# Moving half of a top-k list search out of a norm stage and into the mixture behind it, with the mixture's first gathers spread over the norm's turns

**Profiler page.** The page is one execution under the profiler, slowest core; times in us unless marked ns, Lnnn a source line. Parts: engine busy times, 40 slices in busy tenths (PEclk is TensorE's granted clock), DMA queues, the critical chain, the costliest instruction groups (busy, mean ns, idle before and its releaser), DMA issues. The chain is left out here.

```text
span 1785.8 us, 43098 instructions
## 1 busy us (share of the span) xinstructions
PE 1554.3 (87%) x13365; PEld 1244.8 (70%) x13366; DVE 909.9 (51%) x2816; ACT 766.4 (43%) x1490; POOL 720.6 (40%) x1082
## 2 busy tenths in 40 slices
PE   8678998999647649999999969999999982999999
PEld 5468988998646627887778745556555551999998
DVE  3781134023358853555555547777777773333333
ACT  7665400620055423333333226667666751444443
POOL 0351500230044367766666521655555565111111
PEclk9757999999865569999999989999999995999999
DMA  6331298259786621111111020111111112333333
GB/s 163 110 104 50 76 238 250 85 136 238 234 240 194 184 75 52 53 46 47 46 45 46 9 113 25 38 38 45 41 41 35 46 39 73 98 103 102 101 103 95
DMA packets 178262, 171.98 MB, mean 96 GB/s; under 512 B 34522, under 2 KB 164300, under 8 KB 176616
## 3 DMA queue, kind: packets, MB, share of 16 engines
q1 hardware_dynamic: 162584, 136.96, 26.9%
q0 software_dynamic: 15552, 33.33, 6.2%
HBM read 117.28 MB, written 52.93 MB: 95 GB/s over the span
## 5 line engine op out<-in xcount | busy, mean ns | idle before, releaser
L895 POOL DMA_INDIRECT xs_f<-xn_dram,rows x240 | 228.3, 951 | 113.7 <-issue 67.5
L1821 ACT ACTIVATE hid_i<-p_ui,b1e 128x256 f32<-128x256 f32 x280 | 117.6, 471 | 177.2 <-PE p_ui L1774 175.5
L1559 DVE TENSOR_TENSOR probs_g<-p_sc,decay 126x1008 f32<-126x1008 f32 x128 | 153.7, 1201 | 63.3 <-PE p_sc L1326 62.2
L476 PE MATMUL p_c<-x_buf,toep 126*126 126x128 f32 x768 | 159.6, 290 | 21.9 <-DMA toep<-filt_dram 19.3
L1515 POOL DMA_INDIRECT xs_dram<-xs,idx x128 | 128.9, 1007 | 84.6 <-DVE idx L1627 45.0
L529 DVE TENSOR_TENSOR x_buf<-p_c,x_buf 126x512 f32<-126x512 f32 x64 | 44.3, 692 | 214.8 <-PE p_c L477 214.8
L477 PE MATMUL p_c<-x_buf,toep 126*126 126x128 f32 x768 | 149.9, 277 | 0.0
L492 ACT ACTIVATE x_buf<-p_p 126x512 f32<-126x512 f32 x128 | 79.0, 617 | 153.1 <-PE p_p L455 153.1
L1020 ACT ACTIVATE hid<-p,b 128x512 f32<-128x512 f32 x128 | 88.0, 687 | 127.3 <-PE p L951 126.3
L476 PEld LDWEIGHTS p_c<-x_buf,toep 126*126 126x126 f32 x768 | 117.3, 193 | 32.2 <-issue 22.2
L1785 PE MATMUL p_yi<-w,hid_i 128*128 x1120 | 138.3, 277 | 0.5
(11 more groups left out here) (233 smaller groups left out, 3048.9 us busy)
## 6 DMA issues: line engine op xcount, KB each, us to landing
toep<-filt_dram SPq DMA_DIRECT2D x192, 248.1 KB
xs_i<-xs_dram SPq DMA_DIRECT2D x70, 128.0 KB, 2.0
h_i<-h_dram SPq DMA_DIRECT2D x70, 128.0 KB, 2.0
out<-res SPq DMA_DIRECT2D x70, 128.0 KB, 1.7
h_dram<-ht SPq DMA_DIRECT2D x32, 252.0 KB
att_dram<-x_buf POOLq DMA_DIRECT2D x4, 2016.0 KB, 11.3
h<-h_dram SPq DMA_DIRECT2D x16, 504.0 KB
att<-att_dram SPq DMA_DIRECT2D x64, 126.0 KB
```

The lines of the kernel that those rows point to most:

```text
L476: pe.matmul(to, near, x[:, o, :, p, ch * B:(ch + 1) * B], start=True, stop=False)
L895: pool.indirect_dma_start(xs[:, c % 2, b, :], None, xn_dram[:, :], bass.IndirectOffsetOnAxis(ap=rows[:, p, b * EP + c:b * EP + c + 1], axi ...
L1559: dve.tensor_tensor(probs[:, n % 2, :, :].rearrange("t (r p) x -> t r (p x)", p=2), p_s[0:HALF, :, 0:2 * HALF], decay[:, :, :].rearrange(" ...
L1821: m = act.activation(hid[:, u, c, :], p_u[u][c // 2][:, c % 2 * RB:(c % 2 + 1) * RB], ACT.Relu, bias=b1e[:, u, c:c + 1])
```

**Starting point.**

| what | value |
|---|---|
| three runs, us | 1779.06, 1779.67, 1786.36 (median 1779.67) |
| the profiled execution's own time, us | 1787.49 |
| its span, us | 1785.8 |
| PE, DVE, ACT, POOL busy over the span | 87%, 51%, 43%, 40% |
| 500 to 520 us (norm, no search yet): DVE busy, DMA share | 14.44 of 20 us, 0.88 |
| 590 to 600 us (norm, searching): DVE busy, DMA share | 9.49 of 10 us, 0.77 |
| 630 to 640 us (norm's end): PE, DVE, POOL busy | 1.37, 9.30, 7.56 of 10 us |
| 670 to 680 us (mixture's first group): PE, DVE, POOL busy | 9.26, 1.38, 7.40 of 10 us |
| 720 to 760 us (mixture's loop): PE, DVE, POOL busy | 40.00, 20.44, 29.39 of 40 us |

**Computes.**

```python
h = tok(x)                                   # 64 x 252 x 128
h = h + attn0(layernorm(h))                  # long convolutions
# ffn0, expert choice, k = 252 * 2 // 8 = 63
S = softmax(x @ Wg)                          # x = layernorm(h)
G, I = top_k(swapaxes(S, 1, 2), k)           # per sequence and expert
ex = take_along_axis(x[:, None], I[..., None], axis=2)
out = gelu(ex @ W1 + b1) @ W2 + b2
h = h + zeros_like(x).at[batch, I].add(G[..., None] * out)
h = h + attn1(layernorm(h))
h = h + ffn1(layernorm(h))                   # top-1 routing, sorted
```

**Patch.** The search of groups 0 and 1 (`EARLY = 2`) stays in the norm, two rounds a turn where there was one. Groups 2 and 3 are searched in the mixture's first group of steps: 4, 5, 5 and 2 rounds behind the outputs of steps 0 to 3; their picks are turned by TensorE in steps 2 and 3 and their tables written in steps 3 and 4. The lists' buffers outlive the norm, and each group's lists have their own buffer. The first 16 gathers are issued one a turn from turn 20, and read only the first four quads' rows, so they wait for these quads' stores alone.

```diff
+EARLY = 2
+def search_round(dve, ch, lists, g, r):
+    st, work, vals, ids, both_v, both_i = lists[:6]
+    left = st[:, g, :] if r == 0 else work[:, g % 2, :]
+    found = slice(8 * r, 8 * r + 8)
+    ch.link(dve.max(vals[:, g, found], left))
+    ch.link(dve.max_index(ids[:, g, found], vals[:, g, found], left))
+    if r < ROUNDS - 1:
+        ch.link(dve.match_replace(work[:, g % 2, :], vals[:, g, found], left, -1.0))
+        return None
+    ch.link(dve.memset(vals[:, g, TOPK:SLOTS], 0.0))
+    dve.tensor_copy(both_i[:, g % 2, :, :], ids[:, g, :].unsqueeze(1).to_broadcast([128, 2, SLOTS]))
+    return dve.tensor_copy(both_v[:, g % 2, :, :], vals[:, g, :].unsqueeze(1).to_broadcast([128, 2, SLOTS]))
...
 # attach_and_choose, TensorE
-            turns(((7, of_group(turn_probs)), (8 + ROUNDS, of_group(turn_picks)), (0, back), (1, logits)))
+            turns(((7, of_group(turn_probs)), (8 + ROUNDS // 2, of_early(turn_picks)), (0, back), (1, logits)))
 # attach_and_choose, GpSimd
-            turns(((0, rstd),))
-            pool.wait_ge(tables, 1)
...
-            for u in range(U):
-                pool.wait_ge(xn_out[u], 16 * (NQ // U))
...
+            def gather(m):
+                c, b = m // G, m % G
+                if m == 0:
+                    pool.wait_ge(tables, 1)
...
+                    for u in range(U):
+                        pool.wait_ge(xn_out[u], 16)
+                    apart(pool)
+                pool.indirect_dma_start(xs[:, c, b, :], None, xn_dram[0:G * L, :],
...
+            turns(((0, rstd), (QG + 8 + ROUNDS // 2, gathers)))
 # attach_and_choose, VectorE
-                  + tuple((8 + r, of_group(search(r))) for r in range(ROUNDS))
-                  + ((8 + ROUNDS, of_group(keep_picks)),))
+                  + tuple((8 + r // 2, of_early(search(r))) for r in range(ROUNDS))
+                  + ((8 + ROUNDS // 2, of_early(keep_picks)),))
 # mixture0
+        LATE = [(g, r) for g in range(EARLY, NBG) for r in range(ROUNDS)]
+        ROUNDS_AT = (0, 4, 9, 14, len(LATE))
+        PICKS_AT = (2, 3)
+        TABLES_AT = (3, 4)
 # mixture0, GpSimd, ahead of its loop
+            pool.wait_ge(tables, NBG - EARLY)
 # mixture0, TensorE
+            def turn_picks(n):
+                pe.wait_ge(picked, n + 1)
+                since(pe, tables, n)
+                for r, of in enumerate((both_i, both_v)):
+                    m = pe.transpose(p_o[:, r * 128:(r + 1) * 128], of[:, (n + EARLY) % 2, :, :].rearrange("p c s -> p (c s)"), ident[:, :])
+                m.then_inc(picks_t, 1)
...
                         turn(s + 1, (c + 1) % EP)
+                    if isinstance(s, int) and s in PICKS_AT:
+                        turn_picks(PICKS_AT.index(s))
 # mixture0, VectorE
+                    if not first and isinstance(s, int) and s in TABLES_AT:
+                        keep_picks(TABLES_AT.index(s))
...
                         keep_y(s - 1, i if c else i - 1, p if c else 1 - p, (c - 1) % EP)
+                    if first:
+                        if s in TABLES_AT:
+                            keep_picks(TABLES_AT.index(s))
+                        for n in range(ROUNDS_AT[c], ROUNDS_AT[c + 1]):
+                            search(n)
```

More of the change, by code:

```diff
@@ L60 @@
 WIDE = 64
+QG = 8
+BG = 2 * QG
+NBG = NQ // QG
+ROUNDS = SLOTS // 8
+EARLY = 2
 PASSES = F // WIDE
@@ L111, in staggered, with take_picks @@
         peeled(n)
+def search_round(dve, ch, lists, g, r):
[10 more added lines that the diff above has]
+    return dve.tensor_copy(both_v[:, g % 2, :, :], vals[:, g, :].unsqueeze(1).to_broadcast([128, 2, SLOTS]))
+def take_picks(dve, ch, picks, lists, g, p_v, p_i):
+    slot_token, slot_gate, slot_row = picks
+    first_row, rowf = lists[6:]
+    cols = slice(g * BG * EP, (g + 1) * BG * EP)
+    for p in range(2):
+        lanes = slice(p * SLOTS, (p + 1) * SLOTS)
+        dve.tensor_copy(slot_gate[lanes, cols], p_v[lanes, :].rearrange("s (n p) -> s p n", p=2)[:, p, :])
+        m = dve.tensor_copy(slot_token[lanes, cols], p_i[lanes, :].rearrange("s (n p) -> s p n", p=2)[:, p, :])
+    ch.link(m)
+    ch.link(dve.tensor_tensor(rowf[:, cols], slot_token[:, cols], first_row[:, cols], ALU.add))
+    return dve.tensor_copy(slot_row[:, cols], rowf[:, cols])
 class Tools:
@@ L537, in _, with attach_and_choose @@
                         m.then_inc(prod_done, 1)
-def attach_and_choose(nc, k, d, ident, h0_dram, att_dram, h, xn_dram, picks, weights0, first):
+def attach_and_choose(nc, k, d, ident, h0_dram, att_dram, h, xn_dram, picks, lists, weights0, first):
     ctx = ExitStack()
@@ L547, in attach_and_choose @@
         WL = 96
[L548 to L551, removed]
         G = 8
@@ L566, in attach_and_choose @@
         mx = k.sb(ctx, "mx", [HALF, 2, 2 * BG])
[L567 to L575, removed]
+        st, both_v, both_i, first_row = lists[0], lists[4], lists[5], lists[6]
+        slot_row = picks[2]
         rows, xs, xs_in = first
@@ L621, in take, with of_early @@
                 if n % QG == QG - 1:
+                    step(n // QG)
+            return take
+        def of_early(step):
+            def take(n):
+                if n % QG == QG - 1 and n // QG < EARLY:
                     step(n // QG)
@@ L736, in rstd, with gathers @@
                 pool.tensor_scalar(lbi[:, u, :], lmr[:, u, :], -1.0, None, ALU.mult).then_inc(rstd_done, 1)
-            turns(((0, rstd),))
-            pool.wait_ge(tables, 1)
-            pool.tensor_copy(rows[:, 0, :], slot_row[:, 0:G * EP]).then_inc(rows_copied, 1)
-            pool.wait_ge(rows_copied, 1)
-            for u in range(U):
-                pool.wait_ge(xn_out[u], 16 * (NQ // U))
[L744 to L748, removed]
+            def gather(m):
+                c, b = m // G, m % G
+                if m == 0:
+                    pool.wait_ge(tables, 1)
+                    pool.tensor_copy(rows[:, 0, :], slot_row[:, 0:G * EP]).then_inc(rows_copied, 1)
+                    pool.wait_ge(rows_copied, 1)
+                    for u in range(U):
+                        pool.wait_ge(xn_out[u], 16)
+                    apart(pool)
+                pool.indirect_dma_start(xs[:, c, b, :], None, xn_dram[0:G * L, :],
+                                        bass.IndirectOffsetOnAxis(ap=rows[:, 0, b * EP + c:b * EP + c + 1], axis=0)).then_inc(xs_in[c], 16)
+            def gathers(n):
+                if n < 2 * G:
+                    gather(n)
+            turns(((0, rstd), (QG + 8 + ROUNDS // 2, gathers)))
         @block.vector
@@ L793, in keep_probs @@
                 dve.wait_ge(s_t, g + 1)
-                dve.tensor_copy(st[:, g % 2, :], p_s[g % 2][:, 0:L]).then_inc(s_kept, 1)
+                dve.tensor_copy(st[:, g, :], p_s[g % 2][:, 0:L]).then_inc(s_kept, 1)
             def search(r):
@@ L800, in step @@
                         dve.wait_ge(s_kept, g + 1)
[L801 to L811, removed]
+                    m = search_round(dve, Chain(dve, round_step, g * ROUNDS + r, 3), lists, g, r)
@@ L812, in search @@
+                    if r == ROUNDS - 1:
+                        m.then_inc(picked, 1)
                 return step
             def keep_picks(g):
-                cols = slice(g * BG * EP, (g + 1) * BG * EP)
-                ch = Chain(dve, table_step, g, 2)
+                dve.wait_ge(first_row_in, 16)
                 dve.wait_ge(picks_t, g + 1)
[L818 to L826, removed]
+                take_picks(dve, Chain(dve, table_step, g, 2), picks, lists, g, p_v[:, 0:128], p_i[:, 0:128]).then_inc(tables, 1)
             turns(((0, join), (4, keep_logits), (5, of_group(shift)), (6, of_group(share)), (7, of_group(keep_probs)))
-                  + tuple((8 + r, of_group(search(r))) for r in range(ROUNDS))
-                  + ((8 + ROUNDS, of_group(keep_picks)),))
@@ L833, in mixture0 @@
-def mixture0(nc, k, d, ident, h, norm_h, kept, base, xn_dram, picks, weights0, first):
+                  + tuple((8 + r // 2, of_early(search(r))) for r in range(ROUNDS))
+                  + ((8 + ROUNDS // 2, of_early(keep_picks)),))
+def mixture0(nc, k, d, ident, h, norm_h, kept, base, xn_dram, picks, lists, weights0, first):
     ctx = ExitStack()
@@ L840, in mixture0 @@
         STEPS = NGR * EP
+        LATE = [(g, r) for g in range(EARLY, NBG) for r in range(ROUNDS)]
+        ROUNDS_AT = (0, 4, 9, 14, len(LATE))
+        PICKS_AT = (2, 3)
+        TABLES_AT = (3, 4)
+        both_v, both_i = lists[4:6]
         w1, b1, w2, b2, token = weights0
@@ L875, in mixture0 @@
         consts = k.sem("consts_f")
+        round_step = k.sem("round_step_f")
+        picked = k.sem("picked_f")
+        picks_t = k.sem("picks_t_f")
+        table_step = k.sem("table_step_f")
+        tables = k.sem("tables_f")
         block = ctx.enter_context(nc.Block())
@@ L969, in out @@
                 pe.wait_ge(back_ready, q + 1)
-                if not (isinstance(q, int) and q == 0):
+                if isinstance(q, int) and q == 0:
```

(18 more changed lines are left out.)

**Effect.** New time over old: 0.995, so faster.

The changed kernel takes 1773.66 us, median of 6 runs (1770.9 to 1780.49), beside 1784.61 us of the kernel before: a ratio of 0.995, 95% interval 0.9926 to 0.9974. By the ratio that is 8.9 us less (0.5% of 1784.61), where 12 us were forecast; the two medians themselves lie 10.95 us apart. The profiled execution took 1779.64 us, its span is 1777.9 us (1785.8 before).

A forecast was written before the change was run, and what follows sets the result against it. VectorE was taken to set the time where the change acts; -17.5 (tail) + 1 (bunching) + 4.5 (TensorE's wait) = -12 us, giving 1767.7 us, between 1761.5 and 1774.5.

The forecast's parts named there:

- I count 1 us lost to the bunching: Norm's turns: the same 16 rounds for groups 0 and 1, bunched in some turns, lose 1 us.
- The tail: Norm after the last quad: without searching groups 2 and 3 it ends at 630 to 632.5, taking 17.5 us off.
- one wait of 4.5 us: Mixture's early steps: TensorE waits some 4.5 us once to turn the last lists; later steps have room for the rest.
- strongest counter-case: Norm's turns: each gather delays its turn by 1.25 us, twelve turns give back 15 us; time about 1782 us.

**Why the prediction was right in direction, and where it was wrong.**

- **Main cause of the outcome.** The change takes the search of two groups of lists out of the norm's tail and issues the mixture's first gathers during the norm's turns. That tail, from the last join to the mixture's first work, fell from 34.59 to 14.84 us. It took both moves: with the gathers left behind all turns the tail was 27.89 us and the kernel took 1787.65 us, no less than the kernel before (1786.09 beside it). Nearly half of the tail's gain came back in the same stage: the sixteen turns ahead of it (from the join of quad 15 to that of quad 31) went from 69.32 to 78.77 us. With the search put back to one round a turn, its picks and the gathers four turns later and all else as changed, they took 69.30 us, and 69.31 us in a second execution.
- **The step that failed: "I count 1 us lost to the bunching".** Bunching means that two rounds now lie in some turns and none in the turns behind them. The sixteen turns grew by 9.45 us. Some of this is work moved forward: the table of the second group (1.3 us on VectorE) and four of the gathers come earlier than with one round a turn, and the tail is 3.2 us shorter for it (14.84 instead of 18.06). What the bunching cost the whole stage is 7.2 us (140.32 instead of 133.09), and 6.2 us in a repeat (139.13 instead of 132.92). The reasoning was that VectorE sets the time of all these turns, so that the same 16 rounds cost the same wherever they lie. Its busy time, 9.5 us of 10, was read from 590 to 600 us, which lies in turns 25 to 28; over the sixteen turns VectorE was busy 59.75 of 69.32 us, and in turn 30 (between joins 30 and 31) 3.67 of 6.47. VectorE did set the turns that hold rounds but neither turned probabilities nor picks (3.56 us with one round, 5.06 with two). The turns in which it takes probabilities or picks that TensorE has turned are set by a chain through three other engines (GpSimd's reciprocal deviation, ScalarE's normalising, TensorE's transposition and logits), and there its waits rose from 6.5 to 14.4 us.
- **Why rounds hid that chain.** In turn 30 VectorE copies a group's probabilities ahead of the next join, in program order, and TensorE has queued their transposition behind quad 29's transposition and quad 28's logits. So the copy starts 7.4 us after quad 29's statistics end, before (605.48 to 612.89) and after (616.01 to 623.43). Before, a search round filled 1.5 us of it; without the round the turn is no shorter (6.54 us, 6.47 before), only idler: the wait is 4.06 us instead of 2.59. The Trainium skill, on its page PSUM — Partial Sum Buffer, section Engine vs sequencer instructions, says that matmuls start and complete in program order. The trace agrees: the probabilities were ready at 617.30, TensorE idled from 619.67 to 620.21 for quad 29's normed rows, and it transposed the probabilities only at 622.76.
- **The proof by removal.** With VectorE's copies of lists and picks one turn behind TensorE's work, still two rounds a turn, these waits fell to 0.8 us and the sixteen turns took 65.51 us. The kernel took 1763.78 us, a ratio of 0.9904 (0.9865 to 0.9942), beside the change's 0.995 (0.9926 to 0.9974).
- **The tail, right and slightly low.** Forecast was 17.5 us off the path, by taking out the search; 19.75 us went. With one round a turn, where the second group's table and half of the gathers still lie in the tail, 16.5 us went.
- **The mixture, right in sum partly by luck.** Forecast was one wait of 4.5 us; the mixture grew by 4.7. The wait came where it was forecast, at the turn of the last lists: TensorE waited 3.90 us, which put the next up matmuls 3.4 us late. But these then ran at a lower clock (0.50 instead of 1.00) and held up what followed by another 1.6 us (5.30 us for eight instead of 3.70), and 0.3 us were won at the mixture's start. The slower clock was in no step of the prediction. With the rounds moved ahead so that the wait was 1.16 us, the mixture took 351.0 us, as before the change.
- **The gathers.** The prediction's strongest counter-case priced them at 15 us, if each delayed its turn by 1.25 us. With the gathers moved behind the turns the sixteen turns still took 77.47 us, against 78.77, 77.99 and 77.42 in three executions with the gathers in their turns: they cost 1.3 us at most.
- **The sum.** By the two profiles, -19.75 + 9.45 + 0.2 + 4.7 = -5.4 us from the first join to the mixture's last step, against -12 forecast. The timed runs give -8.9 us (-13.2 to -4.6 by the interval), and -7.7 us in a repeat (0.9957 of 1785.05), whose profile has -7.2 between the same marks, beside the same profile of before. The time of 1773.66 us lies inside the range of 1761.5 to 1774.5, near its upper end, though the kernel before was itself slower in these runs (1784.61 us instead of the 1779.67 that the forecast started from). With one term 5 to 8 us too small, that the time still came into the range is in part luck: executions alone differ by as much (the first join, ahead of every edit, came at 492.17 to 500.79 us).

**What to carry to other kernels.**

An engine that is 95% busy in a stretch can still be filling a wait in the turns beside it: before moving its work elsewhere, look in the list of waits for what it waits for in the turns that lose the work, and measure the chain from the last common event to that wait. Where an engine that works in program order takes another's result, try letting it do so one turn later: here that took its waits in sixteen turns from 14.4 to 0.8 us and shortened these turns by 13.3 us, more than the 8.9 us that the whole change had gained; in the kernel's time it shows as a ratio of 0.9904 instead of 0.995, with intervals that just overlap. What the later copy alone would do to the kernel before, which has 6.5 us of these waits, was not run. A late request that leaves TensorE idle can cost more than its wait: here 3.90 us of waiting brought 1.6 us of slower matmuls behind it, and 1.16 us brought none.

**What the runs showed of the hardware.**

- After a wait of 3.90 us TensorE's granted clock fell from 1.00 to 0.50 (681 to 683 us), the lower of its two levels, 1.2 instead of 2.4 GHz, and eight matmuls took 5.30 us instead of 3.70. After a wait of 1.16 us it stayed at 1.00. The Trainium skill, on its page TensorE: Matmul & The Clock Gate, section HAM oscillation — how this bites in real kernels, tells of the same: waits for data between bursts of matmuls take the array back to the lower clock. The trace agrees, with 0.50 behind a wait for VectorE's picks.
- Executions differ by as much as the effects under study in stages that no kernel here touched: the first join of the norm came between 492.17 and 500.79 us in eight profiled executions. Differences within one stage, read from marks of the same trace, repeated to 0.2 us for the kernel with one round a turn (133.09 and 132.92) and to 2.3 us for the change's norm (140.32, 139.13 and, with only the mixture's rounds moved, 138.03).
